# Mixture-of-experts stage of a fused attention and feed-forward kernel: the order of an expert's matmuls and evictions

## The edit

The twelve parts of an expert come from one list `WORK` that all engines follow. It goes chunk by chunk: both halves of the first layer for a chunk, then one piece (`("h", 0, q + 1)`) of the next chunk, then the chunk's second layer. The number of parts, the three banks and every instruction's shape stay. `turn_sums` and `keep_share` (the other branch) move to after part `("h", 0, 2)`, and `widen_share` to after `("h", 0, 1)`; POOL waits for the y parts where they now stand.

```diff
-        PARTS = 3 + 3 * FH + 3
+        WORK = [("t", 0, 0), ("t", 0, 1), ("t", 0, 2), ("h", 0, 0), ("h", 1, 0), ("h", 0, 1), ("y", 0, 0),
+                ("h", 1, 1), ("h", 0, 2), ("y", 0, 1), ("h", 1, 2), ("y", 0, 2)]
+        PARTS, TURN_PART, WIDE_PART = len(WORK), WORK.index(("h", 0, 2)), WORK.index(("h", 0, 1))
+        def work(e, kind, f, q):
+            return PARTS * e + WORK.index((kind, f, q)) + 1
@@ tensor engine, expert(e)
+                for k, (kind, f, q) in enumerate(WORK):
+                    at, n = chunks[q]
+                    blocks = range(4 * q, min(4 * q + 4, CT))
+                    dst = free(k)
+                    if kind == "t":
+                        pe.wait_ge(xe_in[3 * par + q], 16 * (e // 2 + 1))
+                        for a in blocks:
+                            i = M.transpose(dst[:, (a % 4) * P:(a % 4 + 1) * P], xe[:, par, a, 2:2 + D], C["identf"][:])
+                    elif kind == "h":
+                        pe.wait_ge(w_in[par], 32 * (e // 2 + 1))
+                        pe.wait_ge(W["part_kept"], work(e, "t", 0, q))
+                        i = M.matmul(dst[:, 0:n], w1_sb[:, par, f * P:(f + 1) * P], xeT[:, at:at + n], start=True, stop=True)
+                    else:
+                        pe.wait_ge(W["part_kept"], work(e, "h", FH - 1, q))
+                        for a in blocks:
+                            for f in range(FH):
+                                i = M.matmul(dst[:, (a % 4) * P:(a % 4 + 1) * P], hT[:, f, a * P:(a + 1) * P],
+                                             w2_sb[:, par, f, :], start=(f == 0), stop=(f == FH - 1))
                     i.then_inc(W["part_ready"], 1)
+                    if k == TURN_PART and e in TURN_AT:
+                        turn_sums(TURN_AT[e])
@@ scalar engine, expert(e)
+                for k, (kind, f, q) in enumerate(WORK):
+                    src = bank[(PARTS * e + k) % BANKS]
+                    act.wait_ge(W["part_ready"], PARTS * e + k + 1)
+                    if kind == "t":
+                        A.activation(xeT[...], src[...], ACT.Identity, ...).then_inc(W["part_kept"], 1)
+                    elif kind == "h":
+                        A.activation(hT[:, f, at:at + n], src[:, 0:n], ACT.Gelu_apprx_tanh).then_inc(W["part_kept"], 1)
+                    else:
+                        act.wait_ge(W["gate_known"], e + 1)
+                        wait_past(act, ye_out[par], 16 * CT * (e // 2))
+                        for a in range(4 * q, min(4 * q + 4, CT)):
+                            i = A.activation(ye[:, par, a, :], src[...], ACT.Copy, scale=gate_e[:, e % 3, a:a + 1])
+                        i.then_inc(W["part_kept"], 1)
+                    if k == WIDE_PART and e in TURN_AT:
                         widen_share(TURN_AT[e])
+                    if k == TURN_PART and e in TURN_AT:
+                        keep_share(TURN_AT[e])
@@ gpsimd, scatters of expert e
-                        pool.wait_ge(W["part_kept"], PARTS * e + 3 + 3 * FH + a // 4 + 1)
+                        pool.wait_ge(W["part_kept"], work(e, "y", 0, a // 4))
```

More of the change, by code:

```diff
@@ L986, in free @@
                     return bank[k % BANKS]
[L988 to L992, removed]
-                    i.then_inc(W["part_ready"], 1)
[L994 to L1010, removed]
+                for k, (kind, f, q) in enumerate(WORK):
[16 more added lines that the diff above has]
+                                             w2_sb[:, par, f, :], start=(f == 0), stop=(f == FH - 1))
+                    i.then_inc(W["part_ready"], 1)
+                    if k == TURN_PART and e in TURN_AT:
+                        turn_sums(TURN_AT[e])
@@ L1310, in expert @@
                 wait_past(act, "part_ready", PARTS * e)
[L1311 to L1319, removed]
-                        widen_share(TURN_AT[e])
@@ L1321, in expert @@
[L1321 to L1330, removed]
+                for k, (kind, f, q) in enumerate(WORK):
+                    at, n = chunks[q]
+                    src = bank[(PARTS * e + k) % BANKS]
+                    act.wait_ge(W["part_ready"], PARTS * e + k + 1)
+                    if kind == "t":
+                        A.activation(xeT[:, at:at + n], src[:, 0:n], ACT.Identity, bias=C["ln2b"][:], scale=C["ln2w"][:]).then_inc(W["part_kept"], 1)
+                    elif kind == "h":
[4 more added lines that the diff above has]
+                        for a in range(4 * q, min(4 * q + 4, CT)):
+                            i = A.activation(ye[:, par, a, :], src[:, (a % 4) * D:(a % 4 + 1) * D], ACT.Copy, scale=gate_e[:, e % 3, a:a + 1])
+                        i.then_inc(W["part_kept"], 1)
+                    if k == WIDE_PART and e in TURN_AT:
+                        widen_share(TURN_AT[e])
+                    if k == TURN_PART and e in TURN_AT:
+                        keep_share(TURN_AT[e])
```

## What the kernel has to compute

```python
x = layernorm(L0_attn_x)                       # 8 x 512 x 128
s = attention_over_heads_of_each_token(x)      # 16 heads of 8, softmax over heads
h1 = x + causal_attention(...)                 # over the 8 rows of one token position
ln2 = layernorm(h1) * w + b
top_p, top_i = top_2(softmax(ln2 @ router))    # 8 experts, capacity 1280 slots each
xt = tokens of each expert                     # 8 x 1280 x 128
fc1 = gelu(einsum("ech,ehf->ecf", xt, moe_w1)) # 128 -> 256
fc2 = einsum("ecf,efh->ech", fc1, moe_w2)      # 256 -> 128
moe = scatter_add(fc2 * padded_probs)          # back to the tokens
out = L0_attn_x + s * silu(h1 + moe)
```

## The kernel as it stood

| | before |
|---|---|
| median of 3 runs | 380.6 us |
| profiled execution, its own time / its span | 381.03 / 379.1 us |
| mean granted PE clock | 0.878 of full speed |
| PE busy | 299.1 us (79%) |
| DVE busy | 340.7 us (90%) |
| ACT busy | 176.7 us (47%) |
| POOL busy | 246.0 us (65%) |
| chain that ended last, by engine | DVE 39%, PE 33%, POOL 12%, issue 6%, ACT 5% |

### Profiler output for the unedited kernel

How to read it: one execution, slowest core, us unless ns; L and a number is a source line. 1 busy time by engine, 2 the same in 40 slices (tenths; PEclk the granted TensorE clock), 3 DMA queues, 4 the chain that set the end, 5 groups by cost and what they waited for, 6 DMA issues and landing times.

```text
span 379.1 us, 5570 instructions
## 1 busy us (share of the span) xinstructions
PE 299.1 (79%) x1916; PEld 253.7 (67%) x1916; DVE 340.7 (90%) x492; ACT 176.7 (47%) x392; POOL 246.0 (65%) x279
## 2 busy tenths in 40 slices
PE   0858349476956599698997999999998979899991
PEld 0746338466955588697986688887968748464940
DVE  5968999999998989999999899999999999995065
ACT  3558375744462051512123557567471596731131
POOL 2099986685300777777778697777767367768460
PEclk9956859785975699899999999999999989886898
DMA  7499999100000111111111973244242321168834
GB/s 189 102 204 216 240 314 285 35 2 0 1 2 0 44 57 51 56 51 56 51 57 37 280 186 116 76 133 134 71 120 71 99 62 43 51 223 301 220 88 138
DMA packets 62090, 42.32 MB, mean 112 GB/s; under 512 B 5673, under 2 KB 58734, under 8 KB 62062
## 3 DMA queue, kind: packets, MB, share of 16 engines
q1 hardware_dynamic: 57454, 32.45, 33.2%
q0 software_dynamic: 4608, 9.51, 7.4%
HBM read 18.65 MB, written 23.30 MB: 111 GB/s over the span
## 4 chain that ended last, share of the span: by engine, by line
DVE 39%; PE 33%; POOL 12%; issue 6%; ACT 5%; SPq 4%; DMA 1%; DVEq 0%; ACTq 0%
DVE prod L341 9%; PE banks L1041 8%; POOL prod L1415 6%; PE banks L1022 5%; PE banks L999 4%; DVE prod L333 4%; DVE score L674 4%; DVE score L511 3%; PE banks L1008 3%; POOL slot_rows L1449 3%; PE banks L1069 3%; PE banks L1067 2%; POOL qkv_h L333 2%; DVE score L661 2%; SPq L358 2%
## 5 line engine op out<-in xcount | busy, mean ns | idle before, releaser
L1449 POOL DMA_INDIRECT slot_rows<-rows_all,scatter_at x64 | 61.5, 961 | 45.3 <-DVE scatter_at L648 26.1
L1487 POOL DMA_INDIRECT expert_rows<-flat,to_at x70 | 69.6, 994 | 30.4 <-issue 18.3
L341 DVE TENSOR_TENSOR prod<-score,banks 128x2048 f32<-128x2048 f32 x28 | 61.9, 2266 | 0.0
L1041 PE MATMUL banks<-c_identf,prod 128*128 128x128 f32 x448 | 53.4, 283 | 3.7 <-DVE prod L341 3.7
L1041 PEld LDWEIGHTS banks<-c_identf,prod 128*128 128x128 f32 x448 | 52.4, 148 | 4.1 <-DVE prod L341 4.1
L1415 POOL TENSOR_TENSOR prod<-rows_all,block_kv 128x64 f32<-128x64 f32 (+3 forms) x64 | 48.4, 789 | 7.7 <-DVE score L511 7.7
L999 PE MATMUL banks<-flat 128*128 128x512 f32 (+1 forms) x96 | 40.5, 570 | 8.5 <-ACT flat L1313 6.8
L999 PEld LDWEIGHTS banks<-flat 128*128 128x128 f32 x96 | 18.5, 202 | 29.1 <-issue 19.7
L1008 PE MATMUL banks<-flat 128*128 128x128 f32 x320 | 37.0, 275 | 0.0
L1008 PEld LDWEIGHTS banks<-flat 128*128 128x128 f32 x320 | 36.8, 192 | 0.3
L895 PE MATMUL banks<-wx,qkv_h 128*128 128x128 f32 x192 | 27.6, 301 | 5.5 <-DVE xn_all L552 3.9
(11 more groups left out here) (215 smaller groups left out, 619.2 us busy)
## 6 DMA issues: line engine op xcount, KB each, us to landing
slot_rows<-prod SPq DMA_DIRECT2D x20, 264.0 KB, 7.8
flat<-slot_rows SPq DMA_DIRECT2D x16, 264.0 KB, 3.4
expert_rows<-prod SPq DMA_DIRECT2D x8, 512.0 KB, 6.0
xn_all<-in_x SPq DMA_DIRECT2D x4, 512.0 KB, 4.9
last_rows<-prod SPq DMA_DIRECT2D x4, 512.0 KB, 7.5
flat<-in_w SPq DMA_DIRECT2D x16, 128.0 KB, 2.6
qkv_h<-expert_rows SPq DMA_DIRECT2D x4, 512.0 KB, 5.7
prod<-expert_rows SPq DMA_DIRECT2D x4, 512.0 KB, 11.0
```

What stands on the lines that cost most here:

```text
L341: return eng.tensor_tensor(value_pair(a // 2)[:, a % 2, :].rearrange("p (g h d) -> p g h d", g=H, h=H), p.rearrange("p h g -> p g h").unsq ...
L1041: i = M.matmul(head_bank(s, p)[:, a * P:(a + 1) * P], value_pair(p)[:, a % 2, g * D:(g + 1) * D], C["identf"][:], is_transpose=True, start ...
L1449: Q.indirect_dma_start(slots_d, bass.IndirectOffsetOnAxis(ap=scatter_at[:, k, n:n + 1], axis=0), z2x[:, h, s, part], None, element_offset= ...
L1487: Q.indirect_dma_start(expert_d if e < E - 1 else last_d, bass.IndirectOffsetOnAxis(ap=to_at[:, e % 3, a:a + 1], axis=0), ye[:, e % 2, a, ...
```

## Expected

The prediction took PE, full in the experts, as the bound: waits of about 2.0 us in five experts and 1.4 us in three, 14 us, less 1.45 us of slack, add 12.5 us, giving 393 us, range 385 to 404 us.

## On the chip

Change in run time: +3.3%.

The kernel after took 391.35 us (median of 4 runs, 391.06 to 392.37) against 380.08 us before (median of 4): the ratio is 1.033, with a 95% interval of 1.024 to 1.042. It is slower, by about 11 us. Executions of one kernel fall into faster and slower ones (the profiled one of the kernel before, 381.03 us, is a slower one), and a ratio compares only the faster ones, so it can differ from the ratio of the medians.

The account below looks back on a forecast made before the run.

Parts of the forecast that it names:

- PE is full, so its gaps count: In the experts PE is busy 16.64 of 17 us, so PE time added there reaches the end, less about 1.45 us.
- The wait before an expert's last part, 1.3 us by the sum of four terms: Last second-layer part: evictions 1.14 us, plus GELU 0.3, plus hand-overs 0.3, less a 0.45 us matmul piece.
- The wait before the middle part, 0.7 us: Before y chunk 1: PE awaits 1.14 + 0.6 + 0.3 us against 1.35 us of matmuls; hidden in experts 1, 3, 4.
- Nothing changes in PE's own time: PE in the experts: matmuls stay the same, nothing is won, and the second layer takes the same 4.63 us.
- The sum of 12.5 us: Whole kernel: about 2.0 us in five experts and 1.4 us in three, 14 us, less 1.45 us of slack.
- forecast as 14 us: PE's waits over the eight experts: about 2.0 us in five and 1.4 us in three.
- the 1.45 us of slack: Before the head sums at 287.75 us PE waited 1.45 us for DVE; this was to absorb that much added time.
- POOL's first scatter comes earlier, and does not matter: In an expert POOL's first scatter comes about 2 us earlier, but POOL is not what ends last.
- The gaps could lower PE's clock and cost up to 10 us more: Gaps of this size could lower PE's granted clock, already 0.878 in the mean, adding up to 10 us.

## Afterwards

### Why the prediction was right

The prediction was 393 us, with a range of 385 to 404 us; 391.35 us was measured. The main cause of the 11 us: ACT works in order, and in the changed order the GELU that the next second-layer part needs is queued behind ACT's eviction of the part before. PE waited 12.0 us for such GELUs in the eight experts, and not at all in the order by layer. (All its waits for GELUs were 14.8 us, of which 2.8 us stand behind a table load, where the order by layer had 1.7 us.) The Trainium skill, page "PSUM — Partial Sum Buffer", section "Engine vs sequencer instructions", says that ScalarE's queue is strict first in, first out; the traces agree, as in expert 5 the GELU's input was ready at 313.25 us and the GELU started only at 313.86, as the four evictions that took 1.14 us from 312.85 came to their end.

- **PE is full, so its gaps count.** Right. In the experts it had waited for DVE only 1.45 us; that slack went, and PE's delay reached the end.
- **The wait before an expert's last part, 1.3 us by the sum of four terms.** Right in mechanism, 1.17 us measured, eight times. The GELU took 0.40 us in place of 0.3, and the matmul piece that PE makes meanwhile 0.60 us in place of 0.45. With only that one piece made before the middle second-layer part, which removes the wait before the middle part too, the kernel took 381.2 us, ratio to before 0.999. Added alone to the order by layer, the same late piece brought the same 1.17 us and 9.1 us in the experts (390.9 us in all, with a stretch behind them that took 44.96 us at a granted clock of 0.77).
- **The wait before the middle part, 0.7 us, hidden in three experts by the moved transposes.** Right in kind, 0.52 us measured in the other five. With one first-layer piece moved to before the first second-layer part, the waits before the first and the middle part were gone, those before the last stayed, and the kernel took 388.0 us.
- **Nothing changes in PE's own time.** This step missed. The second layer, said to take "the same 4.63 us", took 5.17 us by its rows, as its 40 matmuls now run in three broken runs, and 4.69 in place of 4.47 us from start to start in expert 5; the first layer is broken up as well. PE's busy time in the experts rose by 2.4 us (113.15 to 115.53 us), although one spell at the lower clock fell away (the last expert's first layer had taken 6.23 us, 1.7 us more than at the full clock), so the broken runs cost about 4 us (an estimate from these two numbers). Missed too were four waits of 0.71 us before the first part, where the GELU table is loaded; three waits of 0.56 us before the first layer's matmuls had stood there by layer.
- **The sum of 12.5 us.** Close, by terms that partly cancel. The waits behind evictions were 12.0 us, forecast as 14 us; the 1.45 us of slack went as forecast; the broken runs, which the sum had at nothing, added about 4 us and the clock gave 1.7 us back. The experts grew by 14.0 us in the profiled executions (123.93 to 137.94 us), and the stretch behind them shrank by 3.2 us at a higher granted clock (43.48 us at 0.80, 40.29 us at 0.86), which the forecast did not have. That 393 us lies so near to 391.35 us is therefore partly luck.
- **POOL's first scatter comes earlier, and does not matter.** Right: in expert 5 it comes 8.35 us after the transposes in place of 10.0 us. DVE still waited 11.99 us for PE's last head sums (10.11 us before).
- **The gaps could lower PE's clock and cost up to 10 us more.** This did not happen: the granted clock over the experts was 0.99, before 0.97.

That the cause is the eviction's length and not the order by chunk as such is shown in two ways. With one eviction instruction of 0.60 us in place of four that took 1.14 us together (the gate is left out, so the experts add nothing to the output) the wait fell from 1.17 to 0.62 us and PE's idle time in the experts by 5.5 us; by layer the same edit took 0.2 us off it. And with the piece made early the order by chunk took 124.35 us in the experts against 123.93; with 1.7 us less at the lower clock in that execution, the order itself costs about 2 us (an estimate), and not 14. What stays open is the last 2 to 3 us of the medians' difference: they hang on the clock in the stretch behind the experts, and no run held that fixed.

### What to carry to other kernels

In a pipeline of two in-order engines, write down both orders and look, for each matmul that needs an evicted operand, at what the evicting engine must finish before it reaches that eviction: what PE does in between has to cover the evictions that stand in front as well as the operand's own. Here one matmul piece of 0.60 us stood against 1.14 us of evictions and a GELU of 0.40 us. Made one part earlier, the same piece had its GELU in front of the evictions, and the wait was gone. The finer interleaving took no work off PE, which was already nearly full, so it had nothing to win there; and it broke PE's long runs of matmuls, which cost about 2 us (an estimate) even where these waits were gone.

### What the runs showed of the hardware

The stretch behind the experts, the same 148 PE records each time, took from 38.6 to 45.0 us, nearly in step with the granted clock: 38.62 us and 38.66 us at 0.91, 40.29 and 40.33 us at 0.86, 43.40 and 43.48 us at 0.80, 44.96 us at 0.77, 44.60 us at 0.76. The same eight `wout` matmuls show the two levels, before and after:

```profile
336.67 1.16 PE L1069 MATMUL banks<-c_wout,qkv_h 128*128 128x128 f32 x8
...
339.61 2.08 PE L1069 MATMUL banks<-c_wout,qkv_h 128*128 128x128 f32 x8
```

```profile
349.96 1.16 PE L1073 MATMUL banks<-c_wout,qkv_h 128*128 128x128 f32 x8
...
352.10 1.16 PE L1073 MATMUL banks<-c_wout,qkv_h 128*128 128x128 f32 x8
```

1.16 us is the level of 2.4 GHz (granted clock 1.00 over the group) and 2.08 us that of 1.2 GHz (0.50). Before, PE fell to the lower level 2 us into the stretch, after a last expert in which it had waited 2.0 us for ACT; the kernel after held the higher one 3 us longer, although it had waited 4.3 us in its last expert (1.86 + 0.71 + 0.52 + 1.17). So these waits alone do not tell when the clock falls; what does stays open here. One kernel alone ranged from 374.5 to 384.1 us over its runs, so a difference of 1 or 2% in the time of this kernel says little without the lengths of its stages.
